# Routing, scatter and gather of a mixture-of-experts block in three groups, not two

## The diff under test

The 16 pairs form three groups of 6, 6 and 4, not two of 9 and 7. The number of slots of a group is exact (twice its tiles' tokens over 256, plus 7), not rounded up to a multiple of 4, so slots of two groups can share a round of the ring of four. SyncE's loads and stores are one sequence over all slots, a store 8 slots behind its load. The steps are cut so that routing follows pairs 6, 12 and 16. The mix of a chunk is spread over a whole turn, one chunk to a turn from turn 6 on (counted from 0), where it was two chunks a turn in turns 7 and 8; the wait for the second gate moved into the mix. The remaining edits follow from three groups.

```diff
--- before.py
+++ after.py
@@ -20,19 +20,20 @@
     W = D + 1
     LN_EPS, CLIP = 1e-5, 1e-6
 
-    GROUPS = 2
-    GPAIRS = (9, 7)
-    G0 = (0, GPAIRS[0] * PT)
+    GPAIRS = (6, 6, 4)
+    GROUPS = len(GPAIRS)
+    PAIRS_TO = [sum(GPAIRS[:g + 1]) for g in range(GROUPS)]
     GT = tuple(n * PT for n in GPAIRS)
+    G0 = tuple(PT * n - m for n, m in zip(PAIRS_TO, GT))
     GTM = max(GT)
 
 
     SLOT, SH = 2 * TOK, 2
     RING = 4
-    ROUNDS = tuple(-(-(2 * TOK * n // SLOT + E - 1) // RING) for n in GT)
-    ST = tuple(n * RING for n in ROUNDS)
-    S0 = (0, ST[0])
-    SLOTS = sum(ST)
+    ST = tuple(2 * TOK * n // SLOT + E - 1 for n in GT)
+    S0 = tuple(sum(ST[:g]) for g in range(GROUPS + 1))
+    SLOTS = S0[-1]
+    LAG = 2 * RING
     BODY = 2 * RING
     TURNS = SLOTS // BODY
     JT = 2 * TOK * GTM // 2 // SLOT
@@ -40,7 +41,7 @@
     CHUNKS = TILES // CH
     YRING = 8
     LN1 = (0, 2 * PT, TILES)
-    MIX0, MIXES = ST[0] // BODY + 2, 2
+    MIX0 = S0[1] // BODY + 3
     KB = FF // 128
 
     ctx = ExitStack()
@@ -218,19 +219,18 @@
         def steps(eng, step, route, after={}):
 
 
-            for p in range(-1, 3):
+            for p in range(-1, 4):
                 step(p, p % 2)
                 after.get(p, lambda: None)()
 
-            for first, last in ((0, 4), (4, 6)):
+            for g, (first, last) in enumerate(((0, 2), (2, 5))):
                 with eng.Fori(first, last) as n:
                     for k in range(2):
-                        step(2 * n + 3 + k, 1 - k)
-                if first == 0:
-                    route(0)
-            for p in range(PAIRS - 1, PAIRS + 2):
+                        step(2 * n + 4 + k, k)
+                route(g)
+            for p in range(PAIRS - 2, PAIRS + 2):
                 step(p, p % 2)
-            route(1)
+            route(GROUPS - 1)
 
         def ffn_loop(eng, stages, mix=None):
 
@@ -259,22 +259,25 @@
                         t, m = BODY * n + k + d, (k + d) // RING
                         if not static or 0 <= t < SLOTS:
                             run(t, (k + d) % RING, 2 * n + m, e.get(k + d))
-                    if mix:
-                        c = MIXES * (n - MIX0) + k // RING
-                        mix(c, c, k % RING)
-
-            for d, run, _ in stages:
-                for t in range(d):
-                    run(t, t, 0, None)
+                    if mix and k % 2:
+                        mix(n - MIX0, n - MIX0, k // 2)
+
             turn(0)
-            with eng.Fori(1, MIX0) as n:
-                turn(n)
-            with eng.Fori(MIX0, TURNS - 1) as n:
-                turn(n, mix=mix)
-            turn(TURNS - 1)
-            tail = -min(d for d, _, _ in stages)
-            if tail > 0:
-                turn(TURNS, tail)
+            if mix:
+                with eng.Fori(1, MIX0) as n:
+                    turn(n)
+                with eng.Fori(MIX0, TURNS) as n:
+                    turn(n, mix=mix)
+            else:
+                with eng.Fori(1, TURNS) as n:
+                    turn(n)
+            turn(TURNS, SLOTS - TURNS * BODY - min(d for d, _, _ in stages))
+
+        def bisect(bounds, x):
+            return sum(b <= x for b in bounds)
+
+        def stored(k, slots):
+            return len(range(k, slots, RING))
 
         def has(p):
             return not isinstance(p, int) or 0 <= p < PAIRS
@@ -316,48 +319,61 @@
                 sp.dma_start(xg[g].rearrange("(t p) d -> p t d", p=128),
                              zero[:].rearrange("p (o d) -> p o d", o=1).broadcast_to([128, ST[g] * SH, 2 * D])).then_inc(zeroed, 16)
 
+            xgu = [t.rearrange("(n p) d -> n p d", p=SLOT) for t in xg]
+            ygu = [t.rearrange("(n t p) d -> n p t d", p=128, t=SH) for t in yg]
+
+            def load(g, n, k):
+
+                t = RING * n + k
+                if isinstance(n, int):
+                    g = bisect(S0, t) - 1
+                    if t == S0[g]:
+                        sp.wait_ge(scattered[g], 16 * 2 * GT[g])
+                ge(sp, up_done, t - RING + 1)
+                sp.dma_start_transpose(XT[:, k, :].rearrange("p (c r) -> p c r", c=2), xgu[g][t - S0[g]]).then_inc(xt_in[k], 16)
+
+            def store(g, n, k):
+
+                t = RING * n + k
+                if isinstance(n, int):
+                    g = bisect(S0, t) - 1
+                sp.wait_ge(y_ready, t + 1)
+                sp.dma_start(ygu[g][t - S0[g]], YR[:, k, :].rearrange("p (t d) -> p t d", t=SH)).then_inc(y_out[k], 16)
+
+            def ring(n, g=None, h=None):
+
+                for k in range(RING):
+                    if not isinstance(n, int) or RING * n + k < SLOTS:
+                        load(g, n, k)
+                    if not isinstance(n, int) or LAG <= RING * n + k < SLOTS + LAG:
+                        store(h, n - LAG // RING, k)
+
+            sp.wait_ge(ws_ready, E)
+            ring(0)
             sp.wait_ge(x1_link, 2 * PAIRS - 1)
             sp.dma_start(GA[:].rearrange("p (b d) -> p b d", d=D),
                          gsc[:, D:2 * D].rearrange("(o b) d -> o b d", o=1).broadcast_to([128, BATCH, D])).then_inc(gb_in, 16)
-
-            xgu = [t.rearrange("(n u p) d -> n u p d", p=SLOT, u=RING) for t in xg]
-            ygu = [t.rearrange("(n u t p) d -> n u p t d", p=128, t=SH, u=RING) for t in yg]
-
-            def load(g, m, k):
-
-                n = sum(ROUNDS[:g]) + m
-                ge(sp, up_done, RING * (n - 1) + k + 1 if not isinstance(n, int) or n else 0)
-                sp.dma_start_transpose(XT[:, k, :].rearrange("p (c r) -> p c r", c=2), xgu[g][m, k]).then_inc(xt_in[k], 16)
-
-            def store(g, m, k):
-
-                n = sum(ROUNDS[:g]) + m
-                sp.wait_ge(y_ready, RING * n + k + 1)
-                sp.dma_start(ygu[g][m, k], YR[:, k, :].rearrange("p (t d) -> p t d", t=SH)).then_inc(y_out[k], 16)
-
-
-            sp.wait_ge(ws_ready, E)
-            for g in range(GROUPS):
-                sp.wait_ge(scattered[g], 16 * 2 * GT[g])
-                for m in range(2):
-                    for k in range(RING):
-                        load(g, m, k)
-                        if g:
-                            store(g - 1, ROUNDS[g - 1] - 2 + m, k)
-                with sp.Fori(2, ROUNDS[g]) as m:
-                    for k in range(RING):
-                        load(g, m, k)
-                        store(g, m - 2, k)
-            for m in range(2):
-                for k in range(RING):
-                    store(GROUPS - 1, ROUNDS[-1] - 2 + m, k)
+            ring(1)
+            n = LAG // RING
+            cuts = sorted(S0[1:] + tuple(s + LAG for s in S0[1:-1]))
+            for cut in cuts:
+                if cut // RING - n > 1:
+                    with sp.Fori(n, cut // RING) as m:
+                        ring(m, bisect(S0, RING * n) - 1, bisect(S0, RING * n - LAG) - 1)
+                    n = cut // RING
+                while n <= cut // RING:
+                    ring(n)
+                    n += 1
+            while RING * n < SLOTS + LAG:
+                ring(n)
+                n += 1
             outv = A["out"].rearrange("(c t p) d -> c p t d", p=128, t=CH)
             with sp.Fori(0, CHUNKS) as c:
                 sp.wait_ge(mixed, c + 1)
                 sp.dma_start(outv[c], X[:, ds(c * CH * D, CH * D)].rearrange("p (t d) -> p t d", d=D)).then_inc(out_done, 16)
             sp.wait_ge(out_done, 16 * CHUNKS)
             for k in range(RING):
-                sp.wait_ge(y_out[k], 16 * sum(ROUNDS))
+                sp.wait_ge(y_out[k], 16 * stored(k, SLOTS))
 
         @block.gpsimd
         def _(pool):
...
@@ -441,10 +457,11 @@
 
             for g in range(GROUPS):
                 scatter(g)
-            pool.wait_ge(scattered[GROUPS - 1], 16 * 2 * GT[-1])
+            for g in range(GROUPS):
+                pool.wait_ge(scattered[g], 16 * 2 * GT[g])
             for g in range(GROUPS):
                 for k in range(RING):
-                    pool.wait_ge(y_out[k], 16 * sum(ROUNDS[:g + 1]))
+                    pool.wait_ge(y_out[k], 16 * stored(k, S0[g + 1]))
                 for c in range(G0[g] // CH, (G0[g] + GT[g]) // CH):
                     gather(c, g)
                     if c:
...
@@ -855,6 +872,7 @@
 
                 y = YG[:, ds(place * 2 * CH * D, 2 * CH * D)].rearrange("p (k t d) -> p k t d", k=2, t=CH)
                 if part == 0:
+                    dve.wait_ge(gb_in, 16)
                     ge(dve, rows_in, c + 1)
                     cw = CW[:, :, ds(c * CH, CH)].rearrange("p k (t o) -> p k t o", o=1).broadcast_to([128, 2, CH, D])
                     nc.vector.tensor_tensor(y, y, cw, ALU.mult).then_inc(mix_link, 1)
@@ -871,10 +889,9 @@
                     x = X[:, ds(c * CH * D, CH * D)].rearrange("p (t d) -> p t d", d=D)
                     nc.vector.tensor_tensor(x, x, y[:, 0], ALU.add).then_inc(mixed, 1)
 
-            dve.wait_ge(gb_in, 16)
             dve.wait_ge(pos_ready, GROUPS)
```

(16 more changed lines are left out.)

## The computation

```python
mod = (silu(c) @ wmod).reshape(32, 6, 1, -1)
sa, ca, ga, sb, cb, gb = (mod[:, k] for k in range(6))    # ga, gb: at least 0.25 in size
h = layernorm(x) * (1 + ca) + sa
x = x + ga * attention(h)                 # linear attention of one head, 32 wide, with a memory
h = layernorm(x) * (1 + cb) + sb
gate = softmax(h @ w_gate.T)              # 8192 tokens, 8 experts
scores, idx = top_k(gate, 2)
y[e] = gelu(h @ W1[e] + b1[e]) @ W2[e] + b2[e]    # 128 -> 512 -> 128
x = x + gb * sum(scores[k] * y[idx[k]] for k in range(2))
```

## The kernel as it stood

| | |
|---|---|
| median of 3 runs | 838.55 us (834.76 to 839.65) |
| profiled execution, its own time | 838.53 us |
| its span | 836.8 us |
| TensorE matmul busy | 415.4 us (50%), 3994 instructions |
| VectorE busy | 469.9 us (56%) |
| ScalarE busy | 282.8 us (34%) |
| GpSimd busy | 314.5 us (38%) |

### Profiler output for the unedited kernel

One profiled execution on the slowest core, in us unless ns is written; L12 is line 12 of the kernel. 1 busy time (PEld: TensorE's weight loads), 2 busy tenths in 40 slices (PEclk: granted clock), 3 DMA queues, 4 the chain that ended last, 5 costly groups with the idle time before them and its releaser, 6 DMA issues.

```text
span 836.8 us, 13860 instructions
## 1 busy us (share of the span) xinstructions
PE 415.4 (50%) x3994; PEld 342.6 (41%) x3995; DVE 469.9 (56%) x1027; ACT 282.8 (34%) x619; POOL 314.5 (38%) x323
## 2 busy tenths in 40 slices
PE   4446778724100276252139999982111989950000
PEld 3335557613100265130029899970000868840000
DVE  6789998883000287631018888871000879985324
ACT  2235457712000275140007676650000646620000
POOL 3007960007777100077730000027774040028773
PEclk9956567856555585595559999995555899995555
DMA  9896000001111001331214333332221333343222
GB/s 255 299 314 188 0 0 0 0 5 50 53 50 53 16 0 46 82 73 50 66 38 91 98 90 96 92 95 59 57 60 31 81 90 89 89 115 94 76 72 66
DMA packets 120639, 66.50 MB, mean 79 GB/s; under 512 B 50336, under 2 KB 116000, under 8 KB 120352
## 3 DMA queue, kind: packets, MB, share of 16 engines
q1 hardware_dynamic: 112416, 49.32, 21.8%
q0 software_dynamic: 8192, 16.79, 7.0%
HBM read 22.01 MB, written 33.59 MB: 66 GB/s over the span
## 4 chain that ended last, share of the span: by engine, by line
PE 33%; issue 33%; DVE 17%; another core or an unknown queue 5%; POOL 3%; DMA 3%; ACT 2%; SPq 2%; DVEq 1%; ACTq 0%; POOLq 0%
PE psA L1011 15%; PE psA L999 7%; PE psV L999 3%; PE psH L999 3%; POOL ROW L433 3%; DVE ATT L630 2%; DVE ATT L677 2%; DMA gate_rows<-gate_pair 2%; ACT T L493 1%; DMA GA<-gate_rows 1%; DVE AM L641 1%; SPq L301 1%; DVE stats L708 1%; DVE ATT L698 1%
## 5 line engine op out<-in xcount | busy, mean ns | idle before, releaser
L433 POOL DMA_INDIRECT ROW<-slot_out,POS x128 | 129.6, 1013 | 266.7 <-issue 169.3
L422 POOL DMA_INDIRECT slot_rows<-ROW,POS x128 | 125.5, 980 | 183.5 <-issue 105.6
L1011 PE MATMUL psA<-WST,ATT 128*128 x1920 | 143.0, 224 | 76.4 <-issue 74.3
L840 DVE TENSOR_SCALAR ATT<-ATT,f_scales 128x1024 f16<-128x1024 f32 x80 | 60.7, 759 | 179.9 <-remote 155.9
L1011 PEld LDWEIGHTS psA<-WST,ATT 128*128 128x128 f16 x1920 | 120.8, 99 | 96.4 <-issue 90.4
L551 ACT ACTIVATE ATT<-psA,b1T,f_scales 128x256 f32<-128x256 f32 x160 | 77.3, 563 | 115.5 <-remote 78.4
L842 DVE SCALAR_TENSOR_TENSOR ATT<-ATT,f_scales 128x1024 f16<-128x1024 f32 x80 | 102.7, 1284 | 2.8
L551 ACT ACTIVATE ATT<-psV,b1T,f_scales 128x256 f32<-128x256 f32 x80 | 40.9, 561 | 112.5 <-remote 84.0
L999 PE MATMUL psA<-WT,WST 128*128 128x256 f16 x480 | 64.2, 283 | 13.4 <-issue 7.1
L999 PEld LDWEIGHTS psA<-WT,WST 128*128 x480 | 45.7, 101 | 23.0 <-issue 16.2
L999 PE MATMUL psH<-WT,WST 128*128 128x256 f16 x240 | 36.2, 281 | 31.0 <-issue 31.0
(11 more groups left out here) (190 smaller groups left out, 762.9 us busy)
## 6 DMA issues: line engine op xcount, KB each, us to landing
slot_out<-VP SPq DMA_DIRECT2D x80, 128.0 KB
slot_rows<-zero SPq DMA_DIRECT2D x1, 5632.0 KB, 28.7
slot_rows<-zero SPq DMA_DIRECT2D x1, 4608.0 KB, 38.3
X<-in_x SPq DMA_DIRECT2D x8, 512.0 KB, 7.0
WST<-in_W SPq DMA_DIRECT2D x2, 2048.0 KB, 12.2
GA<-gate_rows SPq DMA_DIRECT2D x2, 2048.0 KB, 9.9
out<-X SPq DMA_DIRECT2D x16, 256.0 KB
slot_rows<-ROW,POS POOLq DMA_INDIRECT x128
```

Of the source, the lines that this page charges most:

```text
L422: nc.gpsimd.indirect_dma_start(xg[g], bass.IndirectOffsetOnAxis(ap=POS[:, k * TILES + t:k * TILES + t + 1], axis=0), ROW[:, t * 2 * D:(t + ...
L433: nc.gpsimd.indirect_dma_start(YG[:, o:o + D], None, yg[g], bass.IndirectOffsetOnAxis(ap=POS[:, i:i + 1], axis=0)).then_inc(gathered[c % 2 ...
L840: nc.vector.tensor_scalar(GH[:, k % 2, :], G[:, k % 2, :], f_scales[:, 3:4], None, ALU.mult).then_inc(ghigh_ready, 1)
L1011: last = mm(psD[k % 2][:, h * D:(h + 1) * D], a[:, k % 2, i:i + TOK], W2S[:, ds(e * 2 * FF + b * FF + m * D, D)], start=(m == 0 and c == 0 ...
```

## A guess before measuring

It took GpSimd's indirect calls to shut out the attention and TensorE's expert loop for nearly their own length. Terms -34, +25, +14, +7 and -20 sum to -8 us, with some further gain: 828 us, between 803 and 852.

## Timing with the edit

Run time went up by 1.5%.

| | before | after |
|---|---|---|
| median | 838.47 us (8 runs) | 850.55 us (8 runs, 849.64 to 851.36) |
| profiled execution, its own time | 838.53 us | 849.41 us |
| its span | 836.8 us | 847.4 us |
| TensorE matmul busy | 415.4 us | 439.2 us |
| slots | 80 | 85 |

The ratio is 1.0148 (95% interval 1.0132 to 1.0165): the change makes the kernel slower.

The account below looks back on a forecast made before the run.

Parts of the forecast that it names:

- 24 gathers fewer: In the tail, 56 gathers at 1.42 us each shrink to 32: minus 34 us.
- five more slots: In the expert loop, exact counts in three groups give 85 slots, not 80: plus 14 us.
- 24 more gathers: Calls moved from the tail stop the expert loop for 1.25 us each, less some 5 us of head: plus 25.
- routing +7: A third routing on VectorE, which ran twice before, was estimated to add 7 us.
- free head: Attention runs on for 20 us after a scatter's first call; a second scatter under attention gives this again: minus 20 us.
- the exclusion in the loop: In the expert loop, GpSimd's indirect calls and TensorE's matmuls shut each other out; calls cost nearly their length, about 1.25 us.
- counter-case of the prediction: The free head belongs to one place, not every burst: plus 12, about 851 us; slower by over 1% had 0.24.

## Afterwards

### Why the prediction was wrong

It forecast 828 us (803 to 852) and a gain of over 1% as likeliest; the kernel took 850.55 us against 838.47, 1.5% slower. The time lies within the range, the direction is wrong.

**The main cause.** A run of GpSimd's indirect transfers holds the attention and the expert loop for nearly its whole length, so a third group, which starts scatters and gathers earlier, overlaps almost nothing more, while it needs slots (256 rows of one expert each) of its own. With the third group alone undone, and all else of the change kept, the kernel took 832.98 us, 5 us less than before the change: the third group costs 17.6 us. With three groups, but the same 78 slots as those two, it took 836.0 us: 14.6 of the 17.6 us, most of what the group costs, go with the seven slots more. The 24 gathers that leave the tail make the loop 31.4 us longer and the tail 28.5 us shorter, at equal slots. Against the kernel before there are five slots more, not seven, since two slots of rounding went.

The terms, forecast and measured (before to after, by the profiled spans: up to the third slot, where the expert loop has come to its pace, from there to the last slot, and the tail of gathers and mixing behind it):

| step of the sum | forecast | measured |
|---|---|---|
| tail: 24 gathers fewer | -34 | -25.7 |
| loop: five more slots | +14 | +13.8 (worked out, 5 x 2.76) |
| loop: 24 more gathers | +25 | +23.5 (37.3 - 13.8) |
| up to the third slot: routing +7, a free head -20 | -13 | -1.0 |
| sum | -8 | +10.6 |

How the 37.3 us of the loop divide is an estimate at the undisturbed pace of 2.76 us a slot. By the kernel without the seven slots, whose loop is 14.2 us shorter, a slot is worth 2.0 us there; then the five slots are 10 us and the gathers 27.

- **Right: the exclusion in the loop.** That a gather costs nearly its own length under the experts held. With all gathers behind the expert loop the kernel took 869.4 us, only 18.9 us more, although 96 gathers had lost their cover: they added 138.0 us to the tail, and the loop gave 118.1 of them back.
- **Wrong by some 15 us, the larger of the two errors that turned the sign: the free head.** The prediction said that a second scatter under the attention "gives its free head of 20 us once more". It had read the 20 us between the first call of the scatter, at 185.9 us, and the piece of the chain at 206.02 as time in which the attention went on at its pace. With no scatter under the attention, the third routing ended at 272.6 us, not 384.0: two scatters of 121.7 us in sum held it for 111.4. The free part is about 5 us each. Before the change the 20 us held work that was already under way and 9.73 us of standing, and the stop outlasted the scatter: the last call ended at 277.2 us, and VectorE went on at 284.5. So part of the head comes back behind the last call. The other term of this row held: a third routing, put at 7 us, adds 6.6 (from VectorE's first to its last routing instruction, two routings take 30.0 us before, three take 36.6 after). The row as a whole is off by 12 us; some 3 us in it stay open.

The piece of the chain of before, and the end of the stop in its timeline:

```profile
193.51 9.73 another core or an unknown queue
```

```profile
276.27 0.96 POOL L422 DMA_INDIRECT slot_rows<-ROW,POS  x1 [0.30 <-issue]
...
284.52 0.17 DVE L662 TENSOR_SCALAR DN<-psA 128x8 f32<-128x8 f32 x1 [28.11 <-remote]
```

- **Wrong by 8 us: the tail was priced at its mean call.** The prediction took 34 us off for 24 of the 56 calls, at 1.42 us each. But those 56 calls took 77.8 us and the 32 of after take 50.6, 1.58 us each: only 27.2 less. In both kernels the tail holds 40.07 us of VectorE work, and calls that run beside an unbroken stretch of it are long; there were 6 such calls before and 13 after.

The timeline of after shows both kinds of call:

```profile
793.14 1.75 POOL L449 DMA_INDIRECT ROW<-slot_out,POS  x1 [0.30 <-issue]
...
794.22 0.69 DVE L882 TENSOR_TENSOR ROW<-ROW  x1
...
795.20 1.44 POOL L449 DMA_INDIRECT ROW<-slot_out,POS  x1 [0.30 <-issue]
...
822.72 0.94 POOL L449 DMA_INDIRECT ROW<-slot_out,POS  x1 [0.31 <-issue]
823.96 0.95 POOL L449 DMA_INDIRECT ROW<-slot_out,POS  x1 [0.30 <-issue]
```

Beside the unbroken mix, from 787.6 to 811.8 us, a call takes 1.4 to 1.8 us; with VectorE idle 0.95 us and 0.3 us to the next. The Trainium skill, "SBUF — State Buffer", section "Who interferes with whom", says that a two-input VectorE operation on SBUF contends with what GpSimd reads there. The trace agrees as to the time, 1.75 us against 0.95; that this contention is the reason, no run here shows.

The counter-case of the prediction, that the free head belongs to one place only, gave 851 us and was met at 850.55, but by luck, since two errors cancelled: up to the third slot it had 7 us more where 1.0 less was measured, for a second scatter does bring a small free head, about 5 us, and the tail gave back 8 us less than reckoned.

### What to carry to other kernels

Cutting work into more groups for overlap pays only if the pieces overlap: take one stretch of the trace in which both run, compare each one's pace there with its pace alone, and count only the difference. A head that looks free at the start of a stop counts only after the stop's end has been looked at too. If they exclude each other, what is left of a finer cut is its fixed cost, here slots that each group needs for partly filled experts. To price a tail that gets shorter, ask which work stays and what it does to the calls that stay; the mean call misleads.

### What was not expected of the hardware

- With 96 gathers in the loop turned into plain transfers of as many rows and bytes from the same engine, which leave out the choice of the rows, the kernel took 735.8 us, 114.8 less. TensorE was busy for 62.41 of the 65 us in which it had been busy for 14.40, and a call took 534 ns, not 947. The larger cost is in the form of the transfer, with the scattered rows that go with it, not in where it stands.
- In a stop TensorE's granted clock was near the lower of its two levels, 1.2 GHz (0.53 of full speed over the 65 us of which it was busy for 14.40), and at the upper for nearly all of the stretch behind (0.98), busy for 76.52 of 79 us.
- What TensorE lacks in a stop stays open. Within one chain without a wait its matmuls come singly, each after 1.8 to 2.5 us of idle time; no row shows what brings the next one. VectorE is not stopped in this way in the tail: from 786.0 to 811.8 us of after it mixes beside the calls without a break, 0.69 us for each addition, as behind the last call.

The Trainium skill, "SBUF — State Buffer", section "Who interferes with whom", says that a DMA never contends with a compute engine. The loop under indirect transfers shows otherwise in effect, 14.40 us busy of 65 against 62.41 under plain ones, by whatever path; the measurement decides.

The Trainium skill, "Runtime: NRT & Kernel Launch", section "Instruction fetch mechanics", says that an engine's instructions themselves come by a DMA queue; that this is what stood still, no run here shows.
